# Segment sums of gathered rows: seven row buffers, gathers written out tile by tile, row numbers read in place

## The chip, the cores and the metric

The kernel runs on one core of a Trainium2 chip. The metric is the device time of one launch in microseconds (us), lower is better. A profile of one execution shows what each engine did: PE (TensorE, matrix products), DVE (VectorE), ACT (ScalarE), POOL (GpSimd), SP (SyncE, which here only issues DMA transfers) and the core's 16 DMA engines.

## The reference

Four graph layers run one after the other over 10,000 nodes with 512 float32 features and 10,000 edges. Between them stand residual sums and layer norms. Three of the four layers need a sum over edges that fetches a node row for every edge. Cut to that:

```python
# layer 1: neighbour mean
msg = xn[edge_index[0]]
agg = jax.ops.segment_sum(msg, edge_index[1], num_segments=N)
# layer 2: per head, weighted by the softmax of the edge scores
outs.append(jax.ops.segment_sum(alpha[:, None] * Wx[v_src], v_tgt, num_segments=n))
# layer 3: neighbour mean
msg = local_feats[src]
agg = jax.ops.segment_sum(msg, dst, num_segments=n)
```

So each of the three reads 10,000 rows of 2 KB by a list of source nodes, adds up the rows that share a destination, and hands the sums to the next stage.

## The kernel before

The program is a chain of stages. Each stage allocates its tiles and semaphores, gives every engine its own instruction stream, and ends with a barrier of all engines, so that no work of a stage overlaps the next. Edges are sorted by destination at the start, and the sorted list is cut into NET = 79 tiles of 128 edges. `c["src_list"]` holds the source node of edge p of tile t in partition p, column t. `c["same"]` holds for each tile a 128x128 matrix of zeros and ones that says which edges of the tile have the same destination. One product of that matrix with the 128 gathered rows puts the sum of a destination's rows into the row of its edges.

The function `segment_sums` (L861) is called three times: pass 1 (table `x1`, before `conv_nodes`), pass 2 (table `wx` with `weights`, after `edge_softmax`) and pass 3 (table `x3`, before `last_layer`). The profile calls the tables of passes 1 and 3 `x`, and leaves the numbers of the passes out. In each pass, for each tile:

- POOL copies column t of the list into a small tile `idx` (L895) and issues an indirect DMA (a gather, L886) that fetches 128 rows of 2 KB by these numbers into `msg` (in pass 2 into `msg_in`).
- ACT spreads the tile's matrix to float32 in `same` (L908).
- In pass 2 alone, DVE multiplies the rows by the weights of the eight heads (`weigh`, L923), from `msg_in` into `msg`.
- PE multiplies `same` with `msg` into a bank `p_sum` (L943). The profile records a float32 product as two matmuls.
- DVE copies the bank to `res` (`evacuate`, L918).
- SP stores `res` to DRAM (L956), 256 KB a tile.

Each of these buffers has U = 4 slots, and tile t uses slot t % 4. The order is set by the streams themselves and by semaphores. `over_tiles` (L49) writes the first tiles out with constant waits, runs the rest in a hardware loop of four tiles a turn with waits against registers, and writes the last ones out.

POOL's stream deserves a close look. Step t waits until tile t-4's gather has landed (it used the same `idx` slot) and until tiles up to t-5 are summed (in pass 2: weighed). Then it copies column t, and then it issues the gather of tile t-1:

```python
wait(pool, summed if weights is None else weighted, t - U)
wait(pool, gathered[s], landed(t, s, U) - 16)
nc.gpsimd.tensor_copy(idx[s][:, :], c["src_list"][:, bass.ds(t, 1)]).then_inc(staged, 1)
if not isinstance(t, int) or t > 0:
    gather(t - 1, (s - 1) % U)
```

So the gather of tile t-1 is issued only after that of tile t-4 has landed. After the pass, `join_tiles` (L964) repairs the sums that cross from one tile to the next, in a stage of its own.

Of the kernel before, what the change touches and what calls it, by code (L numbers as in the profile page):

```python
# [8 lines left out]
I32 = mybir.dt.int32  # L9
# [3 lines left out]
P = 128  # L13
N = 10000
E = 10000
D = 512
# [7 lines left out]
NET = -(-E // P)  # L24
# [6 lines left out]
HEADS = 8  # L31
DH = D // HEADS
# [9 lines left out]
def wait(eng, signal, value):  # L42

    if isinstance(value, int) and value <= 0:
        return
    eng.wait_ge(signal, value)  # L46
# [31 lines left out]
def landed(t, slot, slots):  # L78

    if isinstance(t, int):  # L80
        return 16 * (t // slots + 1)
    return (t - slot) * (16 // slots) + 16
# [174 lines left out]
def rows(dram, t):  # L257

    return dram[bass.ds(t * P, P), :]
# [601 lines left out]
def segment_sums(nc, c, name, table, sums, weights=None):  # L861

    with Stage(nc, name) as st:
        U = 4
        idx = st.slots(st.sb, "idx", U, [P, 1], I32)
        msg = st.slots(st.sb, "msg", U, [P, D])
        same = st.slots(st.sb, "same", U, [P, P])
        res = st.slots(st.sb, "res", U, [P, D])  # L870
        p_sum = st.slots(st.ps, "p_sum", U)
        zeros = st.sb("zeros", [P, D])
        staged, same_made, summed = st.sem("staged"), st.sem("same_made"), st.sem("summed")
        evacuated, weighted, zeroed, zero_row = (st.sem(n) for n in ("evacuated", "weighted", "zeroed", "zero_row"))
        gathered, stored = st.slots(st.dma_sem, "gathered", U), st.slots(st.sem, "stored", U)
        if weights is not None:
            msg_in = st.slots(st.sb, "msg_in", U, [P, D])

        with nc.Block() as block:
            @block.gpsimd  # L880
            def _(pool):
                dest = msg if weights is None else msg_in
                nc.gpsimd.memset(zeros[:, :], 0.0).then_inc(zeroed, 1)

                def gather(t, s):
                    nc.gpsimd.indirect_dma_start(out=dest[s][:, :], in_=table[:, :], out_offset=None,  # L886
                                                 in_offset=bass.IndirectOffsetOnAxis(ap=idx[s][:, 0:1], axis=0))\
                        .then_inc(gathered[s], 16)

                def stage_and_gather(t, s):  # L890
                    wait(pool, staged, t)

                    wait(pool, summed if weights is None else weighted, t - U)
                    wait(pool, gathered[s], landed(t, s, U) - 16)
                    nc.gpsimd.tensor_copy(idx[s][:, :], c["src_list"][:, bass.ds(t, 1)]).then_inc(staged, 1)  # L895
                    if not isinstance(t, int) or t > 0:
                        gather(t - 1, (s - 1) % U)

                over_tiles(pool, NET, U, (0, stage_and_gather))
                pool.wait_ge(staged, NET)  # L900
                wait(pool, summed if weights is None else weighted, NET - U)
                gather(NET - 1, (NET - 1) % U)

            @block.scalar
            def _(act):
                def spread_same(t, s):
                    wait(act, summed, t - U + 1)
                    nc.scalar.copy(same[s][:, :], c["same"][:, bass.ds(t, 1), :].rearrange("p o m -> p (o m)"))\  # L908
                        .then_inc(same_made, 1)

                over_tiles(act, NET, U, (0, spread_same))

            @block.vector
            def _(dve):
                def evacuate(t, s):
                    wait(dve, summed, t + 1)
                    wait(dve, stored[s], landed(t, s, U) - 16)
                    nc.vector.tensor_copy(res[s][:, :], p_sum[s][:, :]).then_inc(evacuated, 1)  # L918

                def weigh(t, s):  # L920
                    wait(dve, gathered[s], landed(t, s, U))
                    wait(dve, summed, t - U + 1)
                    nc.vector.tensor_tensor(msg[s][:, :].rearrange("p (h d) -> p h d", h=HEADS),  # L923
                                            msg_in[s][:, :].rearrange("p (h d) -> p h d", h=HEADS),
                                            weights[:, bass.ds(t, 1), :].rearrange("p o h -> p (o h)")
                                            .unsqueeze(2).to_broadcast([P, HEADS, DH]),
                                            ALU.mult).then_inc(weighted, 1)

                if weights is None:
                    over_tiles(dve, NET, U, (0, evacuate))  # L930
                else:
                    over_tiles(dve, NET, U, (0, weigh), (1, evacuate))

            @block.tensor
            def _(pe):
                def add_up(t, s):
                    wait(pe, same_made, t + 1)
                    if weights is None:
                        wait(pe, gathered[s], landed(t, s, U))
                    else:  # L940
                        wait(pe, weighted, t + 1)
                    wait(pe, evacuated, t - U + 1)
                    nc.tensor.matmul(p_sum[s][:, :], same[s][:, :], msg[s][:, :], start=True, stop=True)\  # L943
                        .then_inc(summed, 1)

                over_tiles(pe, NET, U, (0, add_up))

            @block.sync
            def _(sp):
                sp.wait_ge(zeroed, 1)  # L950
                sp.dma_start(sums[ZROW:, :], zeros[:, :]).then_inc(zero_row, 16)
                sp.wait_ge(zero_row, 16)

                def store(t, s):
                    wait(sp, evacuated, t + 1)
                    sp.dma_start(rows(sums, t), res[s][:, :]).then_inc(stored[s], 16)  # L956

                over_tiles(sp, NET, U, (0, store))
                for s in range(U):
                    sp.wait_ge(stored[s], 16 * len(range(s, NET, U)))  # L960
    join_tiles(nc, c, name + "_join", sums)


# [1436 lines left out]
```

## Time and profile before

| what | us |
|---|---|
| median of 3 runs | 4104.45 |
| lowest, highest | 4102.44, 4107.91 |
| the profiled execution, whole | 4104.09 |
| the profiled execution, span from first to last instruction | 4102.4 |
| steady part of pass 1, first to last evacuation (79 tiles) | 2054.1 to 2205.9 |
| the same of pass 2 | 3181.8 to 3334.6 |
| the same of pass 3 | 3643.0 to 3796.0 |

The span is 1.7 us shorter than the whole execution, and the profiled execution is 0.4 us under the median. The three passes take some 153 us each, which is 11% of the span together. As every stage ends with a barrier, a microsecond that a pass gains or loses is a microsecond of the whole.

How to read the rows further down: a window gives, for each engine, its busy time and in brackets its number of instructions, then the mean granted clock of TensorE (1.00 is 2.4 GHz, 0.50 is 1.2 GHz), the mean busy share of the 16 DMA engines, and the rate in GB/s, which counts gathers and stores together. The queue q0 carries what POOL issues (the gathers), q1 what SP issues (the stores). "To landing" is the time from issue to the completion of a transfer.

### The profile page before, as it was taken

What the parts mean: (1) busy time and instruction counts of PE and PEld (TensorE: products, weight loads), DVE (VectorE), ACT (ScalarE), POOL (GpSimd) and SP (SyncE); (2) the same over time, 40 slices, a digit from 0 to 9 for tenths busy, and PEclk for the clock granted to TensorE, in tenths of its full rate; (3) what the DMA queues carried; (4) which work ended last, traced back from release to release, by engine and by line L of the source; (5) the groups of instructions that cost most, each with busy time, mean ns of one, the idle gap of its engine ahead of it and who ended that gap; (6) DMA issues with size and microseconds to landing.
All of it is one profiled execution on the core that took longest, in us unless ns stands there. A gap on an engine that the chain in (4) does not pass through costs nothing. (4 is left out here: it accounts for less than half of the span.)

```text
span 4102.4 us, 64458 instructions
## 1 busy us (share of the span) xinstructions
PE 3341.2 (81%) x15056; PEld 2428.5 (59%) x15056; DVE 2705.9 (66%) x5963; ACT 1262.8 (31%) x2956; POOL 2202.9 (54%) x2770
## 2 busy tenths in 40 slices
PE   6999999769998899997564997899400659976799
PEld 4888888635555677776211886788300127741677
DVE  5333333269998699999233998888313658843798
ACT  0111111148887566665010111222100112211222
POOL 1111111286663699998253775666584667755332
PEclk9999999879999999999587999899755879988999
DMA  3333333444443444443285675688300879978798
GB/s 115 117 116 116 116 117 116 136 140 140 141 142 108 145 143 143 142 143 96 71 262 181 204 218 182 210 257 257 94 6 10 258 236 308 307 241 265 255 298 266
DMA packets 380028, 699.30 MB, mean 170 GB/s; under 512 B 88890, under 2 KB 91497, under 8 KB 379818
## 3 DMA queue, kind: packets, MB, share of 16 engines
q1 hardware_dynamic: 313658, 506.57, 37.7%
q0 software_dynamic: 66288, 191.78, 16.6%
q8 instruction: 34, 0.56, 0.1%
q14 instruction: 48, 0.39, 0.0%
HBM read 403.31 MB, written 294.76 MB: 170 GB/s over the span
## 5 line engine op out<-in xcount | busy, mean ns | idle before, releaser
L943 PE MATMUL sums_p_sum<-sums_msg,sums_same 128*128 128x512 f32 x474 | 315.5, 773 | 171.1 <-DMA sums_msg<-x,sums_idx 65.4
L236 PE MATMUL sort_p_out<-sort_w_lo,sort_xT_hi 128*128 128x512 f32 x948 | 370.7, 391 | 0.0
L236 PE MATMUL sort_p_out<-sort_w_hi,sort_xT_hi 128*128 128x512 f32 x948 | 370.5, 391 | 0.0
L430 DVE TENSOR_TENSOR sort_res<-sort_p_out,sort_bias 128x512 f32<-128x512 f32 x158 | 109.3, 692 | 390.1 <-PE sort_p_out L236 390.1
L943 PEld LDWEIGHTS sums_p_sum<-sums_msg,sums_same 128*128 128x128 f32 x474 | 87.8, 224 | 397.9 <-issue 247.6
L533 POOL CAST sort_pos_i<-sort_rank 125x1 int32 (+1 forms) x80 | 16.9, 212 | 570.3 <-DVE sort_rank L419 513.5
L918 DVE COPY sums_res<-sums_p_sum 128x512 f32<-128x512 f32 x237 | 163.4, 689 | 223.6 <-PE sums_p_sum L943 223.2
L236 PE MATMUL sort_p_out<-sort_w_hi,sort_xT_lo 128*128 128x512 f32 x948 | 271.6, 408 | 0.0
L236 PEld LDWEIGHTS sort_p_out<-sort_w_lo,sort_xT_hi 128*128 128x128 f32 x948 | 178.1, 188 | 40.5
L908 ACT CAST sums_same<-all_same 128x128 f32 (+1 forms) x237 | 69.7, 297 | 428.3 <-PE sums_p_sum L943 388.0
L236 PEld LDWEIGHTS sort_p_out<-sort_w_hi,sort_xT_hi 128*128 128x128 f32 x948 | 177.9, 188 | 39.7
L886 POOL DMA_INDIRECT sums_msg<-x,sums_idx x158 | 152.7, 966 | 68.0 <-POOL sums_idx L895 42.2
L236 PEld LDWEIGHTS sort_p_out<-sort_w_hi,sort_xT_lo 128*128 128x128 f32 x948 | 166.5, 189 | 26.4
L505 ACT COPY sort_res<-sort_p_out 128x512 f32<-128x512 f32 x79 | 46.5, 588 | 414.9 <-PE sort_p_out L236 414.9
L1942 POOL DMA_INDIRECT scores_part<-uv,scores_idx x158 | 151.1, 956 | 36.5 <-DVE scores_raw L1967 14.6
L2005 PE MATMUL scores_p_s<-all_ident,scores_key_in 128*128 128x128 f32 x5 | 1.3, 432 | 193.3 <-DVE scores_key_in L2046 193.3
L1755 POOL TENSOR_TENSOR heads_yt<-heads_yt,heads_xt 128x512 f32<-128x512 f32 x79 | 118.8, 1504 | 69.0 <-DVE heads_yt L1800 69.0
L671 DVE SCALAR_TENSOR_TENSOR messages_msg<-messages_second_w,messages_second_z 128x512 f32<-128x512 f32 x79 | 154.4, 1954 | 0.9 <-ACT messages_second_w L667 0.9
L1750 POOL TENSOR_TENSOR heads_xt<-heads_xt,heads_shift_row 128x512 f32<-128x512 f32 x79 | 102.8, 1301 | 60.1 <-DMA heads_xt<-x 30.2
L1591 POOL TENSOR_TENSOR conv_yt<-conv_v,other_rows 128x512 f32<-128x512 f32 x78 | 100.1, 1284 | 63.4 <-DVE conv_v L1640 63.3
L2177 POOL TENSOR_TENSOR combine_xt<-combine_xt,combine_agg 128x512 f32<-128x512 f32 x79 | 103.0, 1304 | 54.9 <-DMA combine_xt<-x 51.6
L1155 POOL TENSOR_TENSOR update_y_norm<-update_y_norm,update_beta 128x512 f32<-128x512 f32 x79 | 125.6, 1590 | 6.2
(440 smaller groups left out, 10450.5 us busy)
## 6 DMA issues: line engine op xcount, KB each, us to landing
sums<-sums_res SPq DMA_DIRECT2D x237, 256.0 KB, 4.1
from_src<-sort_res SPq DMA_DIRECT2D x79, 256.0 KB, 2.0
from_dst<-sort_res SPq DMA_DIRECT2D x79, 256.0 KB, 2.6
from_x<-sort_res SPq DMA_DIRECT2D x79, 256.0 KB, 2.0
sums<-messages_res SPq DMA_DIRECT2D x79, 256.0 KB, 2.0
update_fx<-from_x SPq DMA_DIRECT2D x79, 256.0 KB, 2.6
x<-update_res SPq DMA_DIRECT2D x79, 256.0 KB, 4.1
conv_xt<-x SPq DMA_DIRECT2D x79, 256.0 KB, 3.1
```

The source lines that it names most:

```text
L236: ins = nc.tensor.matmul(out, x_half[:, i, :], w_half[:, j, :], start=n == 0, stop=n == len(products) - 1)
L430: nc.vector.tensor_tensor(res[n][s % 2][:, :], p_out[n][:, :], bias[n][:, :], ALU.add)\
L671: self.nc.vector.scalar_tensor_tensor(out, self.w[s][:, :], 0.5, self.z[s][:, :], ALU.subtract, ALU.mult).then_inc(self.made, 1)
L886: nc.gpsimd.indirect_dma_start(out=dest[s][:, :], in_=table[:, :], out_offset=None, in_offset=bass.IndirectOffsetOnAxis(ap=idx[s][:, 0:1], ...
L918: nc.vector.tensor_copy(res[s][:, :], p_sum[s][:, :]).then_inc(evacuated, 1)
L943: nc.tensor.matmul(p_sum[s][:, :], same[s][:, :], msg[s][:, :], start=True, stop=True)\
L1155: nc.gpsimd.tensor_tensor(y_norm[s][:, :], y_norm[s][:, :], vecs["beta"][:, :], ALU.add)\
L1591: nc.gpsimd.tensor_tensor(yt[s][:, :], v[s % 2][:, :], given, ALU.add).then_inc(attended, 1)
L1750: nc.gpsimd.tensor_tensor(xt[s][:, :], xt[s][:, :], shift_row[:, :], ALU.add).then_inc(shifted, 1)
L1755: nc.gpsimd.tensor_tensor(yt[s][:, :], yt[s][:, :], xt[s][:, :], ALU.add).then_inc(summed, 1)
L1942: nc.gpsimd.indirect_dma_start(out=part[n][s][:, :], in_=uv[:, :], out_offset=None, in_offset=bass.IndirectOffsetOnAxis(ap=idx[n][s][:, 0: ...
L2177: nc.gpsimd.tensor_tensor(xt[s][:, :], xt[s][:, :], agg.rows[s][:, :], ALU.add).then_inc(summed, 1)
```

## The change

In the three passes the gathered rows get seven buffers (`dest`, named `rows`), while `same`, `res`, `p_sum`, and in pass 2 the weighed rows `msg`, keep four, now called R. The small tile `idx`, its copies and its semaphore are gone: a gather takes its row numbers straight from the column of `c["src_list"]`. POOL's 79 gathers are written out, each with one wait: gather t waits until tile t-7 is summed (in pass 2: weighed). PE's 79 products are written out too, and in pass 2 DVE's stream, because seven does not divide the loop's turn of four. ACT, SP, and DVE in passes 1 and 3 keep their loops.

```diff
@@ -863,87 +863,68 @@
     with Stage(nc, name) as st:
-        U = 4
-        idx = st.slots(st.sb, "idx", U, [P, 1], I32)
-        msg = st.slots(st.sb, "msg", U, [P, D])
-        same = st.slots(st.sb, "same", U, [P, P])
-        res = st.slots(st.sb, "res", U, [P, D])
-        p_sum = st.slots(st.ps, "p_sum", U)
+        U, R = 7, 4
+        dest = st.slots(st.sb, "rows", U, [P, D])
+        same, res = st.slots(st.sb, "same", R, [P, P]), st.slots(st.sb, "res", R, [P, D])
+        p_sum = st.slots(st.ps, "p_sum", R)
         zeros = st.sb("zeros", [P, D])
-        staged, same_made, summed = st.sem("staged"), st.sem("same_made"), st.sem("summed")
+        same_made, summed = st.sem("same_made"), st.sem("summed")
         evacuated, weighted, zeroed, zero_row = (st.sem(n) for n in ("evacuated", "weighted", "zeroed", "zero_row"))
-        gathered, stored = st.slots(st.dma_sem, "gathered", U), st.slots(st.sem, "stored", U)
-        if weights is not None:
-            msg_in = st.slots(st.sb, "msg_in", U, [P, D])
+        gathered, stored = st.slots(st.dma_sem, "gathered", U), st.slots(st.sem, "stored", R)
+        msg = dest if weights is None else st.slots(st.sb, "msg", R, [P, D])
 
         with nc.Block() as block:
             @block.gpsimd
             def _(pool):
-                dest = msg if weights is None else msg_in
                 nc.gpsimd.memset(zeros[:, :], 0.0).then_inc(zeroed, 1)
-
-                def gather(t, s):
-                    nc.gpsimd.indirect_dma_start(out=dest[s][:, :], in_=table[:, :], out_offset=None,
-                                                 in_offset=bass.IndirectOffsetOnAxis(ap=idx[s][:, 0:1], axis=0))\
-                        .then_inc(gathered[s], 16)
-
-                def stage_and_gather(t, s):
-                    wait(pool, staged, t)
-
-                    wait(pool, summed if weights is None else weighted, t - U)
-                    wait(pool, gathered[s], landed(t, s, U) - 16)
-                    nc.gpsimd.tensor_copy(idx[s][:, :], c["src_list"][:, bass.ds(t, 1)]).then_inc(staged, 1)
-                    if not isinstance(t, int) or t > 0:
-                        gather(t - 1, (s - 1) % U)
-
-                over_tiles(pool, NET, U, (0, stage_and_gather))
-                pool.wait_ge(staged, NET)
-                wait(pool, summed if weights is None else weighted, NET - U)
-                gather(NET - 1, (NET - 1) % U)
+                for t in range(NET):
+                    wait(pool, summed if weights is None else weighted, t - U + 1)
+                    nc.gpsimd.indirect_dma_start(out=dest[t % U][:, :], in_=table[:, :], out_offset=None,
+                                                 in_offset=bass.IndirectOffsetOnAxis(ap=c["src_list"][:, t:t + 1], axis=0))\
+                        .then_inc(gathered[t % U], 16)
 
             @block.scalar
             def _(act):
                 def spread_same(t, s):
-                    wait(act, summed, t - U + 1)
+                    wait(act, summed, t - R + 1)
                     nc.scalar.copy(same[s][:, :], c["same"][:, bass.ds(t, 1), :].rearrange("p o m -> p (o m)"))\
                         .then_inc(same_made, 1)
 
-                over_tiles(act, NET, U, (0, spread_same))
+                over_tiles(act, NET, R, (0, spread_same))
 
             @block.vector
             def _(dve):
                 def evacuate(t, s):
                     wait(dve, summed, t + 1)
-                    wait(dve, stored[s], landed(t, s, U) - 16)
+                    wait(dve, stored[s], landed(t, s, R) - 16)
                     nc.vector.tensor_copy(res[s][:, :], p_sum[s][:, :]).then_inc(evacuated, 1)
 
-                def weigh(t, s):
-                    wait(dve, gathered[s], landed(t, s, U))
-                    wait(dve, summed, t - U + 1)
-                    nc.vector.tensor_tensor(msg[s][:, :].rearrange("p (h d) -> p h d", h=HEADS),
-                                            msg_in[s][:, :].rearrange("p (h d) -> p h d", h=HEADS),
-                                            weights[:, bass.ds(t, 1), :].rearrange("p o h -> p (o h)")
-                                            .unsqueeze(2).to_broadcast([P, HEADS, DH]),
+                if weights is None:
+                    over_tiles(dve, NET, R, (0, evacuate))
+                    return
+                for t in range(NET):
+                    dve.wait_ge(gathered[t % U], 16 * (t // U + 1))
+                    wait(dve, summed, t - R + 1)
+                    nc.vector.tensor_tensor(msg[t % R][:, :].rearrange("p (h d) -> p h d", h=HEADS),
+                                            dest[t % U][:, :].rearrange("p (h d) -> p h d", h=HEADS),
+                                            weights[:, t, :].unsqueeze(2).to_broadcast([P, HEADS, DH]),
                                             ALU.mult).then_inc(weighted, 1)
-
-                if weights is None:
-                    over_tiles(dve, NET, U, (0, evacuate))
-                else:
-                    over_tiles(dve, NET, U, (0, weigh), (1, evacuate))
+                    if t > 0:
+                        evacuate(t - 1, (t - 1) % R)
+                evacuate(NET - 1, (NET - 1) % R)
 
             @block.tensor
             def _(pe):
-                def add_up(t, s):
-                    wait(pe, same_made, t + 1)
+                for t in range(NET):
+                    pe.wait_ge(same_made, t + 1)
                     if weights is None:
-                        wait(pe, gathered[s], landed(t, s, U))
+                        pe.wait_ge(gathered[t % U], 16 * (t // U + 1))
                     else:
-                        wait(pe, weighted, t + 1)
-                    wait(pe, evacuated, t - U + 1)
-                    nc.tensor.matmul(p_sum[s][:, :], same[s][:, :], msg[s][:, :], start=True, stop=True)\
+                        pe.wait_ge(weighted, t + 1)
+                    wait(pe, evacuated, t - R + 1)
+                    rows_in = dest[t % U] if weights is None else msg[t % R]
+                    nc.tensor.matmul(p_sum[t % R][:, :], same[t % R][:, :], rows_in[:, :], start=True, stop=True)\
                         .then_inc(summed, 1)
-
-                over_tiles(pe, NET, U, (0, add_up))
 
             @block.sync
             def _(sp):
@@ -955,9 +936,9 @@
                     wait(sp, evacuated, t + 1)
                     sp.dma_start(rows(sums, t), res[s][:, :]).then_inc(stored[s], 16)
 
-                over_tiles(sp, NET, U, (0, store))
-                for s in range(U):
-                    sp.wait_ge(stored[s], 16 * len(range(s, NET, U)))
+                over_tiles(sp, NET, R, (0, store))
+                for s in range(R):
+                    sp.wait_ge(stored[s], 16 * len(range(s, NET, R)))
     join_tiles(nc, c, name + "_join", sums)
```

POOL's stream in pass 1 is the first place. Before, it stands in the source as pairs of copy and gather; signal0 to signal3 are the landings of gathers by slot, signal8 counts copies and signal10 products:

```order
L883 MEMSET sums_zeros 128x512
L895 COPY sums_idx<-all_src_list 128x1
L895 COPY sums_idx<-all_src_list 128x1 [waits signal8]
L886 DMA sums_msg<-x,sums_idx 128x512
...
L895 COPY sums_idx<-all_src_list 128x1 [waits signal1,signal10,signal8]
L886 DMA sums_msg<-x,sums_idx 128x512
L895 COPY sums_idx<-all_src_list 128x1 [waits signal2,signal10,signal8]
L886 DMA sums_msg<-x,sums_idx 128x512
```

Now the same stream from the start of pass 1 to the next stage; signal9 counts products:

```order
L877 UNCONDITIONAL_BRANCH
L879 MEMSET sums_zeros 128x512
L882 DMA sums_rows<-x,all_src_list 128x512 x7
L882 DMA sums_rows<-x,all_src_list 128x512 [waits signal9] x72
L876 UNCONDITIONAL_BRANCH
L124 ISA [waits barrier_Pool_Activation_PE_DVE_SP_gather]
```

The copies and the waits for landings have gone from POOL, seven gathers stand ahead of the first wait, and 72 follow with one wait each.

DVE's stream in pass 2 is the second place. Before, inside the loop, `weigh` and `evacuate` alternate with register work between them:

```order
L46 REGISTER_ALU [waits signal0]
L923 ISA [waits signal10]
L923 TENSOR_TENSOR sums_msg<-sums_msg_in,weights 128x512
L46 ISA [waits signal10]
L918 COPY sums_res<-sums_p_sum 128x512 [waits signal18]
L46 REGISTER_ALU [waits signal1]
L923 ISA [waits signal10]
L923 TENSOR_TENSOR sums_msg<-sums_msg_in,weights 128x512
L918 COPY sums_res<-sums_p_sum 128x512 [waits signal15,signal10]
```

Now, from the weighing of tile 3 of pass 2 on (signal0 to signal6 are landings, signal9 products, signal14 on the stores by slot):

```order
L908 TENSOR_TENSOR sums_msg<-sums_rows,weights 128x512 [waits signal3]
L900 COPY sums_res<-sums_p_sum 128x512 [waits signal9]
L908 TENSOR_TENSOR sums_msg<-sums_rows,weights 128x512 [waits signal9,signal4]
L900 COPY sums_res<-sums_p_sum 128x512 [waits signal9]
L908 TENSOR_TENSOR sums_msg<-sums_rows,weights 128x512 [waits signal9,signal5]
L900 COPY sums_res<-sums_p_sum 128x512 [waits signal14,signal9]
```

The order of the two operations is the same as before; an evacuation still waits for the store of four tiles ago, and the weighing behind it waits with it.

## Rows read from the trace of the kernel before

**Rows 1.** Windows of steady stretches: passes 1, 2, 3, then three other stages.
```profile
core 0: us, PE busy (x) PEld busy (x) DVE busy (x) ACT busy (x) POOL busy (x), PEclk, DMA share, GB/s
2060.00:2200.00 140.00, 93.76 (x141) 26.50 (x142) 48.83 (x71) 20.96 (x71) 81.40 (x142) 0.85 0.86 268
3190.00:3320.00 130.00, 86.49 (x130) 22.59 (x130) 86.12 (x131) 19.15 (x65) 86.59 (x131) 0.86 0.88 263
3660.00:3780.00 120.00, 79.13 (x121) 22.29 (x122) 41.38 (x61) 17.74 (x61) 69.30 (x122) 0.86 0.84 264
3400.00:3600.00 200.00, 193.62 (x937) 155.45 (x936) 169.08 (x350) 58.71 (x177) 148.28 (x175) 1.00 0.93 309
3880.00:4080.00 200.00, 193.65 (x909) 151.46 (x908) 184.08 (x399) 58.58 (x170) 64.12 (x111) 1.00 0.92 297
1000.00:1200.00 200.00, 200.00 (x760) 115.47 (x759) 196.90 (x243) 165.49 (x344) 125.74 (x174) 1.00 0.47 141
```

**Rows 2.** Line L918, one row a pass: evacuations, ns min/median/max, first and last start.
```profile
L918 DVE COPY sums_res<-sums_p_sum x79: 690/692/693, 2054.1 to 2205.9; 128x512 f32<-128x512 f32 x79
...
L918 DVE COPY sums_res<-sums_p_sum x79: 676/684/693, 3181.8 to 3334.6; 128x512 f32<-128x512 f32 x79
...
L918 DVE COPY sums_res<-sums_p_sum x79: 690/692/693, 3643.0 to 3796.0; 128x512 f32<-128x512 f32 x79
```

**Rows 3.** Timeline inside pass 1: start, duration, engine, line, [idle before, releaser].
```profile
2101.59 21.98 SPq L956 DMA_DIRECT2D sums<-sums_res  x12
...
2103.58 0.96 POOL L886 DMA_INDIRECT sums_msg<-x,sums_idx  x1 [0.50 <-POOL sums_idx L895]
...
2108.45 0.18 POOL L895 COPY sums_idx<-all_src_list 128x1 int32 x1 [0.25 <-DMA sums_msg<-x,sums_idx]
...
2108.47 1.12 PE L943 MATMUL sums_p_sum<-sums_msg,sums_same 128*128 128x512 f32 x2 [0.94 <-DVE sums_res L918]
2109.13 0.97 POOL L886 DMA_INDIRECT sums_msg<-x,sums_idx  x1 [0.50 <-POOL sums_idx L895]
...
2110.88 7.04 PE L943 MATMUL sums_p_sum<-sums_msg,sums_same 128*128 128x512 f32 x8 [1.29 <-DMA sums_msg<-x,sums_idx]
```

**Rows 4.** DMA view of 2060 to 2200, in pass 1: queues, issues with KB and us to landing.
```profile
q0 software_dynamic: 5723, 18.74, 50.7%
q1 hardware_dynamic: 10320, 18.80, 35.1%
q14 instruction: 1, 0.01, 0.0%
...
sums<-sums_res SPq DMA_DIRECT2D x71, 256.0 KB, 4.0
sums_msg<-x,sums_idx POOLq DMA_INDIRECT x72, 4.8
```

**Rows 5.** The same view of 3190 to 3320, in pass 2.
```profile
q0 software_dynamic: 5226, 17.13, 54.0%
q1 hardware_dynamic: 9400, 17.13, 34.5%
...
sums<-sums_res SPq DMA_DIRECT2D x65, 256.0 KB, 4.6
```

**Rows 6.** The same view of 3660 to 3780, in pass 3.
```profile
q0 software_dynamic: 4855, 15.89, 49.6%
q1 hardware_dynamic: 8668, 15.79, 34.6%
```

**Rows 7.** The same view of 1000 to 1200, in the stage of the edge messages.
```profile
q0 software_dynamic: 5440, 17.83, 31.0%
...
sums<-messages_res SPq DMA_DIRECT2D x35, 256.0 KB, 2.0
```

**Rows 8.** Timeline at the start of pass 1.
```profile
2047.48 0.52 POOL L883 MEMSET sums_zeros<- 128x512 f32 x1 [47.05 <-POOLq L124]
...
2048.52 1.01 POOL L886 DMA_INDIRECT sums_msg<-x,sums_idx  x1
2049.54 0.19 POOL L895 COPY sums_idx<-all_src_list 128x1 int32<-128x1 int32 x1
2049.89 0.97 POOL L886 DMA_INDIRECT sums_msg<-x,sums_idx  x1 [0.16 <-issue]
```

**Rows 9.** Line L923, the weighing of pass 2.
```profile
L923 DVE TENSOR_TENSOR sums_msg<-sums_msg_in,weights x79: 680/693/710, 3178.9 to 3332.7; 128x512 f32<-128x512 f32 x79
```

**Rows 10.** Timeline at the end of pass 1 and the start of its join.
```profile
2199.43 0.94 POOL L886 DMA_INDIRECT sums_msg<-x,sums_idx  x1 [0.33 <-issue]
...
2209.70 0.34 SPq L977 DMA_DIRECT2D sums_join_tails<-sums  x1
2210.40 0.92 POOL L982 DMA_INDIRECT sums_join_joined<-sums,all_join_row_i  x1 [10.03 <-SPq L974]
```

**Rows 11.** DMA view of 1700 to 1900: the queues that bring code.
```profile
q8 instruction: 2, 0.03, 0.1%
q14 instruction: 3, 0.02, 0.0%
```

## The prediction

> **What bounds the three passes now.** The change touches nothing but the three passes, so I read only them, in this order: how fast tiles come out, which engine is full, what each tile waits for, and what stands behind that wait. Evacuations give the rate: pass 1 needs (2205.9 - 2054.1) / 78 = 1.946 us a tile, pass 2 (3334.6 - 3181.8) / 78 = 1.959, pass 3 (3796.0 - 3643.0) / 78 = 1.961 [rows 2]. The windows show no full engine: in pass 1 PE is busy for 93.8 of 140 us, POOL for 81.4, DVE for 48.8, and the DMA engines for 0.86 of the time. In pass 2 DVE has 86.1 of 130 and DMA 0.88 [rows 1].
>
> So a tile waits for something that isn't full, and the timeline names it. The gather issued at 2103.58 lands at about 2108.4: POOL's copy starts at 2108.45 and PE's product at 2108.47 [rows 3]. The row of PE names DVE as its releaser, but the bank that this product needs was emptied four tiles ago; the landing fits to 0.02 us. The same landing also opens the next copy, and the gather behind it starts at 2109.13. Between landing and that gather lie 0.68 us, of which 0.18 are the copy and 0.50 the wait for its result. As step t waits for tile t-4 and issues t-1, exactly three gathers are under way. The loop is (4.8 landing + 0.7) / 3 = 1.83 us a tile with the median of [rows 4]; the measured 1.95 is this plus landings above the median. **The bound is the latency of three gathers**, with the DMA engines close behind at 0.84 to 0.88.
>
> **What the change takes away.** The copy and its 0.50 us leave POOL 237 times, and POOL no longer waits for a landing at all. Gather t waits only for tile t-7, so up to seven are under way. With the same landing the loop would be: landing 4.8, product 1.12, and about 0.5 to wake POOL, or 6.4 / 7 = 0.9 us. It stops binding, and still does at a landing of 9 us (10.6 / 7 = 1.5). What matters is the next bound.
>
> **What is late next.** I go through the resources, each per tile.
> - POOL: a gather takes 0.97 and the shortest pause before one is 0.16 [rows 8], together 1.13.
> - DVE in pass 2: a weighing of 0.69 and an evacuation of 0.68 [rows 2, 9], together 1.37.
> - PE: at the higher clock (2.4 GHz) two matmuls take 1.12, at the lower one eight, or four tiles, take 7.04, so 1.76 a tile [rows 3]. The granted clock is 0.85 on average [rows 1], a mix of the two, and the busy time is 93.8 / 71 = 1.32 a tile.
> - Stores: evacuation t waits for store t-4. That loop is 0.69 (evacuation) + 0.18 (to the issue) + landing + 0.1, over 4: at the landing of 4.0 [rows 4] 1.24, at the 4.6 of pass 2 [rows 5] 1.4.
> - DMA: in pass 1 q0 is busy for 50.7% of 140 us and moves 18.74 MB, or 71.5 tiles of 0.262 MB: 0.993 us a gather. q1 gives 35.1% x 140 / 71.7 = 0.685 us a store [rows 4]. Together 1.68. Pass 2: 54.0% x 130 / 65.3 = 1.075, and 0.686: 1.76 [rows 5]. Pass 3: 0.982 and 0.689: 1.67 [rows 6].
>
> DMA comes next. These prices are of work and hardly of queueing: in the messages stage, where the DMA engines are busy for only 0.47 of the time [rows 1], a gather costs 31.0% x 200 / 68.0 = 0.91 [rows 7], and I take the passes' own prices, which have the load in them. What share of the time can the engines be kept busy? The best stages reach 0.93 and 0.92 [rows 1], and both have PE busy for 97% of the time, so DMA may have had no need to do more there. The passes would have nothing else to wait for. Bounds: 0.93 below and 1.00 above. I take **0.95**, near the row that exists.
>
> **The sum.** At 0.95 the tiles need 1.678 / 0.95 = 1.766, 1.760 / 0.95 = 1.853 and 1.671 / 0.95 = 1.759 us. Over 78 intervals: pass 1 (1.946 - 1.766) x 78 = 14.0, pass 2 (1.959 - 1.853) x 78 = 8.3, pass 3 (1.961 - 1.759) x 78 = 15.8, together 38.1. At the start of each pass the first gather leaves at the end of the memset, 2048.00, in place of 2048.52 [rows 8]: 0.5 x 3 = 1.6. In all some **40 us**, so 4104.1 of the profiled execution becomes 4064 (the median of the runs, 4104.45, is 0.4 above it). At 0.93 the gain is 29 + 1.6 = 31, at 1.00 it is 59 + 1.6 = 61.
>
> Edits that I cost at nothing: three more completion signals to reset at a pass's end, since POOL is idle from the last gather (2200.4) to the join (2210.4) while the last tile is summed and stored [rows 10]. ACT's and SP's loops stay. The written-out code of POOL, PE and DVE must be fetched, though; where a loop runs, pass 1 shows one code packet [rows 4]. A long written stretch shows five in 200 us, and the two of q8 took at most 0.1% x 200 x 16 / 2 = 1.6 us each [rows 11]. If each pass drew four more and nobody hid them, that is 4 x 1.6 x 3 = 19 us; the other end is zero. I take zero, as a fetch stalls one engine while up to seven landed tiles lie ready, and use the 19 for the range.
>
> **Rivals.**
> - *The DMA engines are full already.* Then the missing 0.12 to 0.16 is unevenness between 16 engines, and deeper queues only make landings longer. For it: pass 2 runs at 0.88 and isn't faster than pass 1. Against: 0.93 elsewhere, and landings that release POOL and PE at once [rows 3]. Gain 0 to 8, time 4096 to 4104.
> - *Stores take over in part.* Their landing is 2.0 in a lightly loaded stage [rows 7] and 4.0 here with three gathers under way. At 6.1 their loop is (0.97 + 6.1) / 4 = 1.77, the DMA bound itself; at 6.6 it is 1.89. Gain some 15, time about 4089.
> - *Slower: stores stuck behind seven gathers.* From 2.0 to pass 2's 4.6 each of three gathers adds 0.87; seven would make 8.1 and the loop 2.27. It decides from a landing of 6.9, where the loop passes 1.95. But at 2.27 the DMA engines would be busy for only 1.7 / 2.27 = 0.75 and the gathers would drain away, so the two meet between; I put it at 2.05, or 0.1 x 234 = +23: 4127. Against it, too, a store lands sooner than a gather now (4.0 against 4.8) [rows 4]. The Trainium skill, page "DMA: Bandwidth & Descriptors", section "Queues, rings and completion order", says that each DMA engine goes round between the queues that have work, a packet at a time. By that rule a store isn't held up by all gathers ahead of it, and this rival falls away; no row here has seven gathers under way.
> - *Much faster: the busy share is no ceiling.* If packets get shorter with more of them at hand, PE's 1.32 or DVE's 1.37 bind, with pauses about 1.4: (1.955 - 1.4) x 234 = 130, time 3974. Against it: a gather costs more in busy stages (0.99) than in quiet ones (0.91), not less. The same page, section "Bandwidth", puts the ceiling of the 16 ports at 435 GB/s, by which a tile's 0.52 MB would take an estimated 1.2 us; the best window here reaches 309 [rows 1].
>
> **How the numbers follow.** The forecast (DMA-bound at 0.93 to 1.00, some code fetch perhaps): 0.62, its own range 4043 to 4080. Stores in part: 0.14, 4080 to 4096. Full already: 0.12. Slower: 0.08. Much faster: 0.04. The predicted time is 4064. The range takes the forecast, stores in part and the edge of the full case, and a few us below 4043 for a cheaper gather: 4036 to 4100, which leaves out slower, much faster and part of the full case. About 0.2% (8 us) is what a measurement of this kernel can tell from no change, so faster is 0.62 + 0.14 + 0.04 and a little of the full case, 0.80; same 0.12; slower 0.08.
>
> **What would show it.** Right: no copies on POOL; the first seven gathers of a pass 1.1 us apart; gathers that land after 6 us or more, and DMA share 0.93 or higher in the windows of [rows 1]; evacuations 1.76, 1.85 and 1.76 us apart; stores landing under 6. Full already: a share still under 0.90 with landings twice as long. Stores: SP's transfers over 6 us and DVE waiting for them before L900. Much faster: over 320 GB/s. The prediction falls if a gather's price in share moves from 0.99, or if PE stays at the lower clock, where its 1.76 is level with the DMA bound and every pause adds.

## The result and the profile after

The changed kernel takes 3994.34 us (median of 4 runs, 3993.17 to 3996.08) against 4106.18 for the kernel before: a ratio of 0.9728, 95% interval 0.9712 to 0.9745. That is 112 us less. The forecast was 4064 with a range of 4036 to 4100, so the direction was right and the size was not: the gain was named as 40 us. The profiled execution took 3993.17 us, its span is 3991.5.

The evacuations of the three passes, in the view by line (ns min/median/max, first and last start), answer to [rows 2]:

```profile
L900 DVE COPY sums_res<-sums_p_sum x79: 679/691/693, 2053.6 to 2169.5; 128x512 f32<-128x512 f32 x79
...
L900 DVE COPY sums_res<-sums_p_sum x79: 681/691/693, 3143.6 to 3261.7; 128x512 f32<-128x512 f32 x79
...
L900 DVE COPY sums_res<-sums_p_sum x79: 680/692/693, 3566.3 to 3681.4; 128x512 f32<-128x512 f32 x79
```

A tile now takes 115.9 / 78 = 1.486 us in pass 1, 118.1 / 78 = 1.514 in pass 2 and 115.1 / 78 = 1.476 in pass 3. Against 1.946, 1.959 and 1.961 the steady parts give back (0.460 + 0.445 + 0.485) x 78 = 108 of the 111 us by which the span shrank, so the passes account for the gain.

Windows inside the three passes, to be laid beside [rows 1] (busy time and number of instructions by engine, then TensorE's clock, DMA share, GB/s):

```profile
core 0: us, PE busy (x) PEld busy (x) DVE busy (x) ACT busy (x) POOL busy (x), PEclk, DMA share, GB/s
2060.00:2160.00 100.00, 73.43 (x135) 24.79 (x136) 43.49 (x65) 19.95 (x67) 64.74 (x70) 0.93 0.98 351
3150.00:3250.00 100.00, 75.09 (x131) 20.54 (x130) 81.93 (x131) 19.35 (x65) 64.76 (x69) 0.95 0.99 348
3570.00:3670.00 100.00, 71.52 (x136) 22.57 (x134) 43.87 (x66) 19.98 (x68) 65.22 (x70) 0.97 1.00 353
```

The DMA share, 0.84 to 0.88 before, is now 0.98 to 1.00, a factor of some 1.15, but the rate rose from 268 to 351 GB/s, a factor of 1.31. The two don't fit unless a transfer has become cheaper. The DMA view of 2060 to 2160, beside [rows 4], shows which one (queues: packets, MB, share; issues: us to landing):

```profile
q0 software_dynamic: 5506, 18.02, 53.7%
q1 hardware_dynamic: 9351, 17.04, 44.6%
...
sums<-sums_res SPq DMA_DIRECT2D x65, 256.0 KB, 5.0
sums_rows<-x,all_src_list POOLq DMA_INDIRECT x70, 5.8
```

18.02 MB are 68.7 tiles, and 53.7% of 100 us over them is 0.781 us a gather. It was 0.993. A store costs 44.6 / 65.0 = 0.686, which is what it cost before. So of the two the gather alone got cheaper in the engines' busy time, though the same 128 rows of 2 KB are fetched in the same number of packets (5506 / 68.7 = 80 a tile, before 5723 / 71.5 = 80).

The timeline of pass 1 shows who waits now, to be laid beside [rows 3]:

```profile
2101.10 0.94 POOL L882 DMA_INDIRECT sums_rows<-x,all_src_list  x1 [1.29 <-PE sums_p_sum L926]
2101.37 1.31 DVE L900 COPY sums_res<-sums_p_sum 128x512 f32<-128x512 f32 x2 [1.19 <-DMA sums<-sums_res]
...
2102.35 0.94 POOL L882 DMA_INDIRECT sums_rows<-x,all_src_list  x1 [0.30 <-issue]
...
2103.60 0.95 POOL L882 DMA_INDIRECT sums_rows<-x,all_src_list  x1 [0.30 <-PE sums_p_sum L926]
2103.84 1.39 DVE L900 COPY sums_res<-sums_p_sum 128x512 f32<-128x512 f32 x2 [1.17 <-DMA sums<-sums_res]
```

Before, a landing gather released POOL and PE. Now DVE waits for a store to land, evacuates two banks in a row, and waits again. In the waits of 2060 to 2160 DVE's wait for stores comes to 52.3 of 100 us:

```profile
ACT sums_same L890 <- PE sums_p_sum L926: 80.1, 67, 4.4
DVE sums_res L900 <- DMA sums<-sums_res: 52.3, 39, 3.4
```

(ACT's wait above it costs nothing by itself: ACT spreads its matrices up to four tiles ahead of PE.) POOL waits for products in this window too, 23.4 us in 30 waits, but the products themselves wait for banks that DVE has not yet emptied. The four result slots fit the rate of pass 1: with the landing of 5.0 their loop is (0.97 + 5.0) / 4 = 1.49, and a tile takes 1.486. In the other passes the fit is rougher: landings of 4.8 and 5.2 give 1.44 and 1.54, and a tile takes 1.514 and 1.476.

### The profile page after: what moved, and what is told of

It reads as the page before. It is cut to its first block and busy times, and to the rows that moved or that the text cites. A ratio compares the mean times of both kernels' runs of the same rounds, so it can differ in the third digit from the quotient of the medians.

```text
span 3991.5 us, 62677 instructions
## 1 busy us (share of the span) xinstructions
PE 3290.2 (82%) x15056; PEld 2422.5 (61%) x15056; DVE 2697.3 (68%) x5963; ACT 1262.0 (32%) x2956; POOL 2139.7 (54%) x2533
## 3 DMA queue, kind: packets, MB, share of 16 engines
q0 software_dynamic: 66288, 191.78, 15.7%
## 5 line engine op out<-in xcount | busy, mean ns | idle before, releaser
L926 PE MATMUL sums_p_sum<-sums_rows,sums_same 128*128 128x512 f32 x316 | 173.0, 669 | 75.3 <-DVE sums_res L900 48.0
L882 POOL DMA_INDIRECT sums_rows<-x,all_src_list x158 | 149.4, 946 | 76.0 <-PE sums_p_sum L926 47.1
L926 PEld LDWEIGHTS sums_p_sum<-sums_rows,sums_same 128*128 128x128 f32 x316 | 57.1, 205 | 190.8 <-issue 104.6
L2158 POOL TENSOR_TENSOR combine_xt<-combine_xt,combine_agg 128x512 f32<-128x512 f32 x79 | 104.1, 1318 | 52.4 <-DMA combine_xt<-x 47.5
```

The source lines that it names most:

```text
L882: nc.gpsimd.indirect_dma_start(out=dest[t % U][:, :], in_=table[:, :], out_offset=None, in_offset=bass.IndirectOffsetOnAxis(ap=c["src_list ...
L926: nc.tensor.matmul(p_sum[t % R][:, :], same[t % R][:, :], rows_in[:, :], start=True, stop=True)\
L2158: nc.gpsimd.tensor_tensor(xt[s][:, :], xt[s][:, :], agg.rows[s][:, :], ALU.add).then_inc(summed, 1)
```

## The experiments

Two theories stood against each other after the result. **Depth**: a gather's busy time holds waiting, which overlaps with other work when more gathers are under way. **Index**: the numbers read in place, without POOL's copies, make a gather cheaper or POOL quicker. And a third question: is the bound now the DMA engines, at a share of 0.98, or the four result slots? All ratios are to the kernel before on the same chip, with 95% intervals. "Price" is a queue's busy time a tile in a steady window of pass 1. The edits are cut to their main lines.

**e1: the copies are back, seven buffers stay.**

```diff
+                    nc.gpsimd.tensor_copy(idx[t % U][:, :], c["src_list"][:, t:t + 1]).then_inc(staged, 1)
+                    pool.wait_ge(staged, t + 1)
-                                                 in_offset=bass.IndirectOffsetOnAxis(ap=c["src_list"][:, t:t + 1], axis=0))\
+                                                 in_offset=bass.IndirectOffsetOnAxis(ap=idx[t % U][:, 0:1], axis=0))\
```

> The changed kernel with the copy of the row numbers put back (seven small index tiles, copy then gather, each waiting for the other), so that only the buffers are seven. Theory depth (a gather costs less DMA time because more of them are under way): POOL needs about 0.18 + 0.50 + 0.97 = 1.65 us a tile, so the time is bound there, three passes at 1.65 against 1.49, about 4033, and with seven buffers open a gather's DMA price stays near 0.8 us a tile. Theory index (the price fell because the numbers are read in place): price back at 0.99, DMA bound 1.68 / 0.98 = 1.71 or slower, 4047 or more.

Measured: 4006.06 us, ratio 0.9758 (0.9738 to 0.9777), some 12 above the changed kernel, though the two intervals just overlap. Price of a gather 0.79, pass 1 at 1.476 us a tile. The index theory falls as far as the price goes: with copies the gather is as cheap as without. My time for depth was too high as well, since copy and gather take 1.44 us together and not 1.65: the wait between them is 0.27 here, where it was 0.50 in the loop with register waits.

**e2: the changed kernel with three gathers under way.**

```diff
+                    if t >= 3:
+                        pool.wait_ge(gathered[(t - 3) % U], 16 * ((t - 3) // U + 1))
```

> The changed kernel, in which gather t also waits until gather t-3 has landed: three under way as before the change, all else as after it. Depth: the old loop without copy and its wait, (4.8 + 0.2) / 3 = 1.67 us a tile or a little more, some 4040, and a gather's DMA price back near 0.95 to 0.99. Index: price 0.78, a tile at most 1.55, time about 4010.

Measured: 4093.85 us, ratio 0.9970 (0.9959 to 0.9982). One wait on POOL takes back all but 12 us of the gain. The seven buffers, the written-out streams and the numbers read in place are all still there; with three gathers under way they are worth only those 12. Pass 1, by the view of L902 and the DMA view of 2061 to 2189:

```profile
L902 DVE COPY sums_res<-sums_p_sum x79: 690/692/693, 2053.3 to 2200.9; 128x512 f32<-128x512 f32 x79
```

```profile
q0 software_dynamic: 5340, 17.50, 51.6%
q1 hardware_dynamic: 9633, 17.55, 35.8%
...
sums<-sums_res SPq DMA_DIRECT2D x67, 256.0 KB, 4.0
sums_rows<-x,all_src_list POOLq DMA_INDIRECT x68, 4.9
```

A tile takes 147.6 / 78 = 1.892 us, the price of a gather is 51.6% x 128 / 66.8 = 0.99 again, a store still costs 0.68. Depth holds in price and in time. The time I gave for it, 4040, was wrong: I let the copy and its wait, 0.68 us over three gathers, come off in full, and only 0.05 us a tile came off. The timeline shows why:

```profile
2100.32 1.10 PE L928 MATMUL sums_p_sum<-sums_rows,sums_same 128*128 128x512 f32 x2 [0.96 <-ACT sums_same L892]
2100.99 0.95 POOL L884 DMA_INDIRECT sums_rows<-x,all_src_list  x1 [1.11 <-DMA sums_rows<-x,all_src_list]
...
2102.22 1.10 PE L928 MATMUL sums_p_sum<-sums_rows,sums_same 128*128 128x512 f32 x2 [0.80 <-ACT sums_same L892]
2102.89 0.95 POOL L884 DMA_INDIRECT sums_rows<-x,all_src_list  x1 [0.95 <-DMA sums_rows<-x,all_src_list]
```

PE's rows name ACT, but ACT's last casts ended 0.4 to 0.5 us earlier; what releases the product is the landing that POOL waits for too. The gather starts 0.67 or 0.68 us after that product in 39 of the 43 waits for a landing between 2061 and 2189. Before the change the gather started 0.68 after the landing, with the copy in between. So the 0.68 did not belong to the copy: a gather that waits for a landing starts two thirds of a microsecond after it either way.

**e3: four row buffers.** The edit is `U, R = 4, 4`.

> The changed kernel with four row buffers in place of seven: only the copies and the waits for landings are gone. A buffer's loop is landing 5.0 + product 1.2 + wake and issue 0.3 over 4, or 1.63 us a tile (pass 2, with the weighing in it, 1.55). Depth: time about 4027, price between 0.8 and 0.95. Index: the DMA price 0.78 at once and a landing under 5, so 1.5 and 4000.

Measured: 4041.48 us, ratio 0.9844 (0.9824 to 0.9864). Price 0.92 in pass 1, at 1.727 us a tile; in pass 2 the price is 0.81 and the tile takes 1.579, because there a buffer is free once it is weighed. This lies between e2 and the changed kernel, as depth wants it, and 14 us above the 4027 that I had named.

**e5: five gathers under way.** The edit is that of e2 with 5 for 3.

> The changed kernel with at most five gathers under way (gather t also waits until t-5 has landed). Depth, read as a curve: three open gave 1.89 us a tile, four buffers 1.73, seven buffers 1.49. Five open: landing 5.5 + 0.3 over 5 is 1.16, so the latency no longer binds and the four result slots do: 1.50, time 3998, and a gather's DMA price 0.79. If the price needed all seven, 1.6 us and 4020.

Measured: 3999.42 us, ratio 0.9720 (0.9692 to 0.9748), price 0.80, pass 1 at 1.488 us a tile. Five do what seven do.

**e6: three under way, eight result slots.** The edits of e2 and of e4 together.

> Three gathers under way and eight result slots. Depth: the loop of three gathers binds and the result slots can't help, 1.89 us a tile, 4093 within 5. If the result slots were the bound by themselves in the changed kernel and in the one before, it would fall by 30 or more.

Measured: 4101.12 us, ratio 0.9965 (0.9952 to 0.9979), price 1.00. While the gathers' latency binds, result slots are worth nothing.

**e4: eight result slots, seven row buffers.** The banks stay four.

```diff
-        U, R = 7, 4
+        U, R, Q = 7, 4, 8
-        same, res = st.slots(st.sb, "same", R, [P, P]), st.slots(st.sb, "res", R, [P, D])
+        same, res = st.slots(st.sb, "same", R, [P, P]), st.slots(st.sb, "res", Q, [P, D])
-                    wait(dve, stored[s], landed(t, s, R) - 16)
-                    nc.vector.tensor_copy(res[s][:, :], p_sum[s][:, :]).then_inc(evacuated, 1)
+                    wait(dve, stored[s], landed(t, s, Q) - 16)
+                    nc.vector.tensor_copy(res[s][:, :], p_sum[s % R][:, :]).then_inc(evacuated, 1)
```

> The changed kernel with eight result slots in place of four (banks stay four): evacuation t waits for store t-8. If the DMA engines are the bound at a share of 0.98, the stores' landing grows and the time stays at 3994, within 6 us. If the loop of four stores is the bound ((0.97 + 5.0) / 4 = 1.49, what the tiles take), the time falls to PE's or POOL's 1.3 us a tile: (1.49 - 1.33) x 234 = 37 less, 3957.

Measured: 3960.2 us, ratio 0.9641 (0.9625 to 0.9657). This beats both kernels: the interval lies clear below that of the changed one. Windows of the passes, the DMA view of 2063 to 2142, and POOL's timeline:

```profile
2063.00:2142.00 79.00, 68.03 (x126) 18.73 (x127) 43.12 (x63) 18.74 (x64) 59.76 (x64) 1.00 1.04 404
3141.00:3224.00 83.00, 68.41 (x126) 18.67 (x126) 78.19 (x126) 18.63 (x63) 62.81 (x65) 1.00 1.03 396
```

```profile
q0 software_dynamic: 4996, 16.39, 52.4%
q1 hardware_dynamic: 8537, 15.54, 51.2%
...
sums<-sums_res SPq DMA_DIRECT2D x62, 256.0 KB, 7.9
sums_rows<-x,all_src_list POOLq DMA_INDIRECT x64, 6.0
```

```profile
2099.67 0.94 POOL L882 DMA_INDIRECT sums_rows<-x,all_src_list  x1 [0.31 <-PE sums_p_sum L926]
2100.92 0.95 POOL L882 DMA_INDIRECT sums_rows<-x,all_src_list  x1 [0.30 <-PE sums_p_sum L926]
2102.17 0.95 POOL L882 DMA_INDIRECT sums_rows<-x,all_src_list  x1 [0.30 <-PE sums_p_sum L926]
```

The changed kernel at a share of 0.98 to 1.00 was not limited by its DMA engines: with more result slots they moved 404 GB/s in place of 351. The price of a gather fell once more, to 52.4% x 79 / 62.5 = 0.66. And the share reads 1.04, which no service time can: the records of packets on one engine overlap. POOL now starts a gather each 1.25 us: over all 79 of pass 1 the pause between two is never above 0.31, and the starts run from 2049.5 to 2147.3, or 97.8 / 78 = 1.254 apart. The evacuations are 99.5 / 78 = 1.276 apart. The bound of pass 1 has moved on to POOL. The DMA engines are close behind: DVE still waits for stores, 15.7 us in 23 waits over pass 1, and e7 shows below where their rate levels off.

**e7: no stores beside the gathers.** The kernel of e4, but SP first fills the sums with zeros, then stores one row a tile. It leaves out the other 127 rows, so its whole time (4087.55 us, one run) says nothing; the window lies behind the fill.

```diff
-                    sp.dma_start(rows(sums, t), res[s][:, :]).then_inc(stored[s], 16)
+                    sp.dma_start(sums[bass.ds(t * P, 1), :], res[s][0:1, :]).then_inc(stored[s], 16)
```

> Eight result slots and seven row buffers; SP first writes zeros over all sums of the pass and then stores one row of each tile in place of 128, so the sums are left out but for that row. Read only in the tiles after the zeros. POOL binds at 0.95 + 0.30 = 1.25 us a tile. A gather lands in 3.5, so about three are under way. If a gather's price in DMA time hangs on the number of gathers under way, it is near 0.95 at three; if it hangs on how full the engines are with stores, it rises above 0.95 or stays there though the share of the engines falls to 0.75; if both streams only compete for bandwidth, it falls to 0.66 or less.

DMA view of 2130 to 2200:

```profile
q0 software_dynamic: 4264, 13.94, 68.6%
q1 hardware_dynamic: 114, 0.12, 0.5%
...
sums_rows<-x,all_src_list POOLq DMA_INDIRECT x52, 3.7
```

With the DMA engines to themselves, POOL's 1.25 us a tile and 3.7 / 1.25 = 3.0 gathers under way, a gather costs 68.6% x 70 / 53.2 = 0.90, far more than 0.66 in e4, where stores take the other half of the engines. So the price does not come down just because the engines are free or the tiles fast, and the 0.90 stands without stores to compete with. Of my three cases none fits cleanly; the first comes nearest. At equal depth the price is 0.90 without stores and 0.92 with them in e3, a difference no larger than that between two runs of the changed kernel (0.78 and 0.76).

The fill gives a second reading. For 25 us SP's stores have the engines almost to themselves, and no wait of the program holds them up:

```profile
2075.00:2100.00 25.00, 0.00 (x0) 0.00 (x0) 0.00 (x0) 0.00 (x0) 0.00 (x0) 0.50 1.05 405
```

```profile
q1 hardware_dynamic: 5412, 9.86, 102.6%
q0 software_dynamic: 88, 0.27, 2.6%
...
sums<-sums_zeros SPq DMA_DIRECT2D x36, 256.0 KB, 3.8
```

This stream levels off at 405 GB/s, with the share at 1.05. At POOL's pace of 1.254 us, e4 asks for two tiles of 0.262 MB each, or 418 GB/s, and its best slices read 417 to 419. So e4 has two bounds within a few per cent of each other, and a faster POOL alone would bring little; that is an estimate from these rows, and no run tests it.

**e8: neighbouring rows.** The kernel before, with the sorted destinations as row numbers.

```diff
-                    nc.gpsimd.tensor_copy(idx[s][:, :], c["src_list"][:, bass.ds(t, 1)]).then_inc(staged, 1)
+                    nc.gpsimd.tensor_copy(idx[s][:, :], c["dst_list"][:, bass.ds(t, 1)]).then_inc(staged, 1)
```

> The kernel before with the sorted destination list as row numbers of the three passes, so the gathers read neighbouring rows, often the same one twice; the sums are those of other rows. If scattered reads make the gather dear (0.99), the price falls to 0.83, what the gathers of the combine stage cost, landings to 4.5 and the time by about (0.3 / 3) x 234 = 23. If only the depth counts, price and time stay: 0.99 and 4106.

Measured: 4106.84 us, one run, beside 4115.11 for the kernel before on that chip; price 50.7% x 131 / 66.7 = 1.00, pass 1 at 1.947 us a tile. Where the rows lie doesn't matter here, with three gathers under way. The difference of 8 us in one run I don't read; pass 1 shows none of it.

**e9: copies kept, eight result slots.** The edits of e1 and e4 together.

> Copies kept as in e1, eight result slots as in e4. If the four result slots hid the copies in the changed kernel, POOL now binds at the 1.44 us a tile that its trace showed (0.19 + 0.27 + 0.97 and a pause), against 1.28 to 1.33 in e4: (1.45 - 1.30) x 234 = 35 above e4, 3995. If reading in place is worth nothing, it stays at 3960.

Measured: 4003.18 us, ratio 0.9738 (0.9713 to 0.9763), which is 0.0097 x 4106 = 40 us above e4 by the ratios. Pass 1 takes 1.455 us a tile, at POOL's 1.44. So reading in place is worth some 40 us once the result slots are out of the way, and some 12 while they bind.

**e10: four row buffers, eight result slots.**

> Four row buffers and eight result slots, the numbers read in place. Depth: at four buffers the loop of landing and product binds in passes 1 and 3 (1.73 and 1.78 us a tile in e3), so eight result slots bring little: 4035 within 8. If the result slots bind in every kernel with more than three under way, it falls to 4000 or less.

Measured: 4059.0 us (two runs, 4052 and 4066), ratio 0.9874 (0.9843 to 0.9904), pass 1 at 1.792 us a tile, price 0.93; I had named 4035. It is no faster than e3; that it reads somewhat slower (0.9844 against 0.9874) lies within the overlap of the two intervals. Latency binds at four buffers.

**e11: the changed kernel again.**

> The changed kernel once more, on the chip of e9 and e10, as their measure: 3994 within 10, ratio 0.973.

Measured: 3999.31 us, ratio 0.9725 (0.9706 to 0.9744).

Pass 1 of all of them in one table. "Under way" is the median landing of a gather divided by the time of a tile.

| kernel | us a tile | landing | under way | gather price | store price |
|---|---|---|---|---|---|
| before | 1.946 | 4.8 | 2.5 | 0.99 | 0.69 |
| e8, neighbouring rows | 1.947 | 5.0 | 2.6 | 1.00 | 0.68 |
| e6, three open, eight results | 1.906 | 5.0 | 2.6 | 1.00 | 0.69 |
| e2, three open | 1.892 | 4.9 | 2.6 | 0.99 | 0.68 |
| e10, four buffers, eight results | 1.792 | 5.4 | 3.0 | 0.93 | 0.69 |
| e3, four buffers | 1.727 | 5.2 | 3.0 | 0.92 | 0.69 |
| e7, no stores | 1.25 | 3.7 | 3.0 | 0.90 | - |
| e1, copies | 1.476 | 5.3 | 3.6 | 0.79 | 0.68 |
| e9, copies, eight results | 1.455 | 5.5 | 3.8 | 0.77 | 0.68 |
| e5, five open | 1.488 | 5.8 | 3.9 | 0.80 | 0.69 |
| changed | 1.486 | 5.8 | 3.9 | 0.78 | 0.69 |
| e11, changed again | 1.444 | 5.7 | 3.9 | 0.76 | 0.68 |
| e4, eight results | 1.276 | 6.0 | 4.7 | 0.66 | 0.68 |

Within the passes the price of a gather falls as more are under way, with copies or without, with stores or without; the store's stands still. Two cautions belong to that. Where both streams run, the two prices add up to the share times the time of a tile, so a shorter tile at a share near 1.00 must show a lower price; only e7 has a short tile and a high price, and so tells depth from speed. It does not tell depth from how full the engines are, as its share is 0.69. And the count of gathers is no law for other stages. Before the change, the combine stage (3400 to 3600) and the last one (3880 to 4080) already had cheap gathers:

```profile
q0 software_dynamic: 4685, 15.34, 24.2%
...
combine_agg<-sums,combine_agg_idx POOLq DMA_INDIRECT x58, 5.4
```

```profile
q0 software_dynamic: 4544, 14.92, 21.9%
...
last_agg<-sums,last_agg_idx POOLq DMA_INDIRECT x56, 4.9
```

That is 24.2% x 200 / 58.5 = 0.83 with 5.4 / 3.42 = 1.6 under way, and 21.9% x 200 / 56.9 = 0.77 with 4.9 / 3.51 = 1.4. Each of these gathers runs beside three other transfers a tile. The messages stage, whose gathers land after 3.5 and 3.7 us, has 3.6 / 2.94 = 1.2 under way and a price of 0.91 [rows 7].

## Why the prediction was wrong

**What bounds the passes: right.** The loop of three gathers was the bound. e2 puts it back by a single wait and gets 1.89 us a tile and 4094 us. One term in it was named wrongly: the 0.68 us between landing and gather is not the copy and the wait for its result, as e2 has 0.67 there without a copy.

**What the change takes away: right in the main.** POOL no longer waits for a landing, and the loop of seven buffers doesn't bind; five would do (e5). The first seven gathers leave 1.25 to 1.3 us apart, not 1.1 as I had it: the pause before a gather is 0.30, not 0.16. That had no effect here, but it is the bound of e4.

**What is late next, the DMA step: wrong, and this is the step that failed.** I took 0.99 for a gather and 0.69 for a store as service times, "of work and hardly of queueing", and divided their sum by a share that couldn't pass 1.00. The term for the gather was the false one. It fell to 0.78 with the change and to 0.66 with e4, where it is level with a store of as many bytes. So about a third of the 0.99 is no work that a gather must cost. The sum at 1.00 would have been 1.68 us a tile; the kernel does 1.486, bound by the four result slots, and e4 1.276 at a share of 1.04. My one check was the gather of the lightly loaded messages stage at 0.91. The two other stages of [rows 1], busier than the passes at shares of 0.93 and 0.92, had gathers at 0.83 and 0.77, and would have spoken against a fixed price.

**The share as a ceiling: wrong for the same reason.** I expected 0.95 and the passes show 0.98 to 1.00, which looked like a confirmation of a DMA bound and wasn't: e4 moves 15% more bytes a second, at a share of 1.04.

**The rivals.** *Full already* falls: landings grew by a fifth, the rate by 31%. *Stores in part* named the right wait and had the right formula: at the measured landing of 5.0 it gives 1.49, and e4 shows that this is what binds. I had cut it off at the DMA floor of 1.77, so its time, 4089, was off by the same false term. *Slower* falls: stores land in 5.0 and not 8.1 with seven gathers allowed. In e4 they do take 7.9, but eight slots make that a loop of (0.97 + 7.9) / 8 = 1.11: DVE waits for some of them, POOL for none. The rule of the Trainium skill that I set beside this rival ("DMA: Bandwidth & Descriptors", "Queues, rings and completion order": each engine goes round between its queues by packets) is borne out as far as the runs reach: with 3.9 gathers under way in place of 2.5, stores land only 1.0 us later. No run has seven under way. *Much faster* was the right one in kind, with 0.04 of the chance: the busy share is no ceiling. It named PE and DVE at 1.4 us as the next bound and 3974 us; the result slots at 1.49 stood ahead of them. What I held against it, that a gather costs more in busy stages than in quiet ones, was not so in the trace of before (0.83 and 0.77 against 0.91). The ceiling of 435 GB/s that the same page of the Trainium skill states under "Bandwidth" was the better guide: the window of e4 reads 404 and its best slices up to 419, still under it.

**Edits costed at nothing.** The first gather of pass 1 leaves at 2047.97, as said. The code queues carry seven packets more in all (37 and 52 against 34 and 48), and the 108 us of the steady parts leave no room for a loss of 19.

**What stays open.** That packets' records overlap is shown by the share of 1.04. That a gather's record holds waiting which overlaps with other work is the reading that fits the fall of its price; it is argued, not shown. What such a packet would wait for, the read from DRAM, the fetch of its descriptor or something else, no run here tells apart, nor why the combine and last stages have a low price with so few gathers under way. What fills the 0.67 us between a landing and a gather that waits for it is open as well.

## What to carry to other kernels

A DMA busy share near 0.9, or even 1.0, doesn't show that the DMA engines are the bound: before taking the busy time of a transfer as its cost, compare it over all stages of the trace, count how many are under way, and ask whether the chain between two of them is a latency. Where it is, more buffers pay until the next ring of slots binds; here rows came first (three to five open, about 100 us), then results (four to eight, another 34), then POOL's 1.25 us a gather, with the DMA engines' own rate just behind it. Size all rings of a pipeline together by landing time over tile time, and read the landing again after each step, since it grows.

## What the runs showed of the hardware

- In pass 1 a 256 KB gather of 2 KB rows held the DMA engines for 0.99 us with 2.5 under way and for 0.66 with 4.7; a 256 KB store for 0.68 to 0.69 in every run. In the combine and last stages a gather held them for 0.83 and 0.77 with 1.6 and 1.4 under way.
- The mean busy share of the 16 engines read 1.04 at 404 GB/s (e4), and 1.05 at 405 GB/s for stores alone (fill of e7).
- With gathers alone, three under way moved 201 GB/s at a share of 0.69.
- Row numbers read in place from a wide tile: a gather takes POOL 0.95 us and 0.30 between two, 1.25 in all; with a copy ahead it takes 0.97, a wait of 0.27 and 0.19 for the copy, and one starts 1.44 after the other.
- A gather that waits for an earlier landing starts 0.67 us after it without a copy of the row numbers (e2), and 0.68 with one (before).
- Scattered or neighbouring rows of 2 KB made no difference to a gather's price with three under way (0.99 and 1.00).
